# A POOL wait in an attention and expert kernel: the fourth pair of a batch's scatters waits for the next step's k products

## The chip, the cores and the metric
The kernel runs on one core of one Trainium2 chip. The metric is the device time of one execution in microseconds (us). Three runs of the kernel before took 375.43, 376.45 and 379.18 us, a median of 376.45 us. A profiled execution of its own gives the trace.

## The reference
Eight batches of 256 tokens with 256 features. Cross attention with 4 heads to 256 context rows of 192 features, then a feed-forward layer with a shared expert and the best 4 of 32 experts for each token:

```python
x = x + _L0_xattn_ref(_layernorm(x), ctx_768, Wq, Wk, Wv, Wo, bo)
x = x + _L0_ffn_ref(_layernorm(x), gw, gb, w1, b1, w3, b3, w2, b2, sw1, sb1, sw3, sb3, sw2, sb2)
# attention: softmax((q Wq^T)(kv Wk^T)^T / 8) (kv Wv^T) Wo^T + bo
# gate: softmax over 32 experts, best 4 of 8 groups kept, then the best 4 experts (weights, indices)
# expert e: silu(x w1 + b1) * (x w3 + b3) @ w2 + b2, times the token's weight for e; summed over experts
# shared: silu(x sw1 + sb1) * (x sw3 + sb3) @ sw2 + sb2
```

## The kernel before
Each engine has its own program in a fixed order, written by hand, and the engines meet at semaphores. The work has three phases.

The first is the attention phase, a loop over batches, called steps. In its step b, PE runs (`step` in the tensor block, L1068): `proj_q(b+1)`, `proj_k(b+1)` and `proj_v(b+1)`, the projections for the next batch; the transposes of the probabilities, `probs_T(b, 0)`, the ranks of batch b-2, `probs_T(b, 1)`; `norm2_T(b-1)`, which transposes the normalized rows of the batch before; attention and gate, the scores of the next batch; and last `project(b)`, the output projection in two halves of 128 rows each. `proj_k` and `proj_v` record their matmuls under the helper's line L93, 12 for k and then 12 for v. The semaphore `k_psum` rises by one with each batch's k products, `proj_psum` by one with each half of a projection, `pT_psum` by one with each half of the probabilities' transposes.

DVE's step b begins with `norm2(b-1)` (L1408): the residual (L1406), the statistics, a reciprocal root in small instructions, between them the routing of batch b-2, and then L1461, which writes the normalized rows into `xn2[:, par]`, one of two buffers that alternate from batch to batch. The buffer holds 128 token rows twice, with 320 words each: 256 features, the expert weights and the row numbers. Before L1461 stands

```python
if not isinstance(b, int) or b >= 2:
    dve.wait_ge(scattered, 16 * TPB * TOPK * (b - 1))
    dve.wait_ge(s["cw_kept"], b - 1)
```

so the buffer is written again only when all 8 scatters of the batch that used it before have landed (each adds 16 to `scattered`), and when POOL has copied its weights. Behind L1461 DVE ranks the tokens of batch b-2 (L1367 to L1386), frees the ranks' PSUM bank at L1373, on which `norm2_T` waits too, and ends with the slots at L1386, which release POOL.

POOL's step b scatters batch b-2 (`scatter`, L601): 8 indirect DMAs (L614), each of which sends 128 rows of `xn2` to rows of the DRAM tensor `dispatch`, in four pairs, and then the copy into `cw` (L617). The first pair waits for the slots and for the batch before to have landed. Each further pair waits for a semaphore that the caller names (`paced`). POOL executes in order, so a pair that waits holds all that is behind it.

SP's loop waits for the v products of a step, then loads the context of a later batch, a part of the expert weights (L453, 1.5 MB) and padding rows, three times; after the loop it waits for the last v products and loads 2.3 MB of weights (L475). All these share the core's DMA engines with POOL's scatters; the profile calls SP's queue q1 and POOL's q0.

The second phase finishes the shared expert; the third runs 128-row tiles of `dispatch` through the experts and adds up the shares. The change does not touch them.

Of the kernel before, what the change touches and what calls it, by code (L numbers as in the profile page):

```python
# [16 lines left out]
BATCHES, LQ, D = 8, 256, 256  # L17
# [3 lines left out]
TPB = LQ // P  # L21
# [155 lines left out]
def build(nc, a, out):  # L177
    with ExitStack() as ctx:
# [346 lines left out]
        def _(pool):  # L525
# [23 lines left out]
            def count(dst, pattern, base, step):  # L549
                return pool.iota(dst, pattern=pattern, base=base, channel_multiplier=step, allow_small_or_imprecise_dtypes=True)  # L550
# [50 lines left out]
            def scatter(b, par, paced=()):  # L601

                last, nth, counts = 16 * TPB * TOPK * b, b + 1, [v for _, v in paced]
                if not isinstance(b, int):
                    last, nth, *counts = (pool.snap(pool.to_reg(v), min_val=1) for v in (last, nth, *counts))
                wait_apart(pool, s["slots_ready"], nth)
                if not isinstance(b, int) or b >= 1:
                    pool.wait_ge(scattered, last)
                for j in range(TPB):
                    for k in range(TOPK):  # L610
                        pair = j * TOPK // 2 + k // 2
                        if paced and pair >= 1 and k % 2 == 0:
                            wait_apart(pool, s[paced[pair - 1][0]], counts[pair - 1])
                        pool.indirect_dma_start(  # L614
                            dispatch, bass.IndirectOffsetOnAxis(ap=slot_now[:, par, j * TOPK + k:j * TOPK + k + 1], axis=0),
                            xn2[:, par, j, :], None).then_inc(scattered, 16)
                pool.tensor_copy(cw[:, ds(TPB * b, TPB), 0:EXPERTS], xn2[:, par, :, D:D + EXPERTS]).then_inc(s["cw_kept"], 1)  # L617

            def step(b, par, tail2):
                if tail2:  # L620
                    last_one = isinstance(b, int) and b == BATCHES - 1
                    scatter(b - 2, par, (("att_psum", TPB * (b + 1)),
                                         ("proj_psum", TPB * b + 1) if last_one else ("scores_psum", TPB * (b + 2)),
                                         ("proj_psum", TPB * (b + 1) if last_one else TPB * b + 1)))

            step(0, 0, False)
            pool.wait_ge(s["weights_rounded"], 2)
            rest(sw13_low[:, :, :], sw13, sw13_high[:, :, :], "weights_split")
# [1067 lines left out]
```

## Time and profile before
| | |
|---|---|
| median of 3 runs | 376.45 us |
| profiled execution | 375.62 us, span 373.9 us |
| busy share of the span | PE 87%, PEld 76%, DVE 72%, ACT 51%, POOL 46% |
| granted TensorE clock, mean | 0.958 of full speed |
| scatters into `dispatch` (L614) | 64, 62.7 us in all, 980 ns each |
| DMA traffic | 68.96 MB, mean 184 GB/s |

Times in the trace count from the start of the span. Busy shares are means over phases with different limits, so a stage is read from its own rows: a timeline row gives the start and the duration of an instruction, in brackets how long its engine was idle before it and what released it. The chain of waits follows the work that ended last back from release to release. A DMA's issue is an instruction of the issuing engine; its packets move later, and its landing is when its semaphore has risen in full.

### The profile page before, as it was taken

To read this page: it belongs to the slowest core of one execution; us is meant where nothing else is said; L and a number is where in the kernel's file an instruction comes from. 1 tells how busy PE (TensorE), PEld (TensorE's weight loads), DVE (VectorE), ACT (ScalarE), POOL (GpSimd) and SP (SyncE) were. 2 spreads that over 40 slices of the span, in tenths; PEclk is the share of its full clock that TensorE was granted. 3 is DMA by queue.
4 is the path that set the end of the run, shared out by engine and by line. 5 is a ranking of instruction groups with operands and counts; after the bars stand their busy time and mean duration, and the time that the engine had idled before them with its cause. 6 is when DMAs were issued, how large, how long until landed. Compare 5 with 4: busy or idle time off the path is not lost.

```text
span 373.9 us, 9872 instructions
## 1 busy us (share of the span) xinstructions
PE 323.7 (87%) x2356; PEld 282.8 (76%) x2357; DVE 270.1 (72%) x910; ACT 189.8 (51%) x622; POOL 171.4 (46%) x202
## 2 busy tenths in 40 slices
PE   2999999999999998999899999999999999985000
PEld 2798988879788877877787798898989898974000
DVE  4598596969696967797986476666767676755585
ACT  2485666757575835626212465566656565642000
POOL 4613003534444353485544056666666576665200
PEclk9999999999999999999989999999999999999555
DMA  6898618392921461121242455665665565647898
GB/s 168 280 389 336 196 65 285 120 308 97 308 88 70 163 241 64 70 73 70 72 136 90 125 158 179 189 189 176 189 189 190 155 207 175 193 150 249 298 375 303
DMA packets 33766, 68.96 MB, mean 184 GB/s; under 512 B 5323, under 2 KB 26092, under 8 KB 32076
## 3 DMA queue, kind: packets, MB, share of 16 engines
q1 hardware_dynamic: 26348, 46.95, 38.9%
q0 software_dynamic: 6960, 21.11, 15.6%
q10 hardware_dynamic: 432, 0.59, 0.6%
q8 instruction: 11, 0.18, 0.2%
q14 instruction: 15, 0.12, 0.1%
HBM read 39.87 MB, written 28.77 MB: 184 GB/s over the span
## 4 chain that ended last, share of the span: by engine, by line
PE 51%; DVE 16%; DMA 10%; issue 8%; ACT 4%; SPq 4%; ACTq 2%; POOL 1%; DVEq 1%; POOLq 0%
PE psS L1166 8%; PE psF L961 5%; PE psF L1166 5%; PE psS L1155 4%; PE psF L1175 4%; DMA xn2T_all<-dispatch 4%; PE psF L93 3%; PE psS L93 3%; DVE nmax L1232 2%; DMA w<-shares 2%; SPq L123 2%; PE psF L1065 2%; PE psS L940 2%; PE psG L1000 2%; PE psG L1175 2%
## 5 line engine op out<-in xcount | busy, mean ns | idle before, releaser
L657 POOL DMA_INDIRECT shares<-xn2T_all,e_number x81 | 84.8, 1047 | 60.5 <-issue 24.8
L614 POOL DMA_INDIRECT dispatch<-work,slot_now x64 | 62.7, 980 | 94.5 <-issue 41.3
L1166 PE MATMUL psS<-work,arena 128*128 128x128 f32 x432 | 57.1, 275 | 0.0
L1166 PEld LDWEIGHTS psS<-work,arena 128*128 128x128 f32 x432 | 52.6, 192 | 0.1
L861 ACT ACTIVATE work<-psS 128x256 f32<-128x256 f32 x81 | 31.0, 384 | 18.3 <-PE psS L1155 14.6
L1626 DVE SCALAR_TENSOR_TENSOR work<-psS,b,work 128x128 f32<-128x128 f32 x54 | 19.0, 351 | 28.4 <-ACT work L872 28.4
L1629 DVE COPY arena<-w 128x512 f32 x81 | 35.1, 434 | 2.0 <-issue 2.0
L1155 PE MATMUL psS<-ident,xn2T_all 128*128 128x128 f32 x162 | 31.5, 277 | 4.0 <-DMA xn2T_all<-dispatch 2.9
L1175 PE MATMUL psF<-w,work 128*128 x108 | 32.4, 382 | 0.8 <-DVE work L1626 0.8
L1155 PEld LDWEIGHTS psS<-ident,xn2T_all 128*128 128x128 f32 x162 | 21.4, 141 | 15.4 <-DMA xn2T_all<-dispatch 6.1
L872 ACT ACTIVATE work<-psS,b 128x128 f32<-128x128 f32 x54 | 19.9, 368 | 23.9 <-PE psS L1166 23.0
L720 ACT ACTIVATE arena<-psS,nmax 128x256 f32<-128x256 f32 x64 | 29.3, 485 | 4.2 <-DVE nmax L1232 4.2
L961 PE MATMUL psF<-arena 128*128 128x64 f32 x256 | 31.0, 275 | 0.2 <-ACT arena L732 0.2
L961 PEld LDWEIGHTS psF<-arena 128*128 128x128 f32 x256 | 29.8, 192 | 0.5 <-ACT arena L732 0.5
L1166 PE MATMUL psF<-work,arena 128*128 128x128 f32 x216 | 28.5, 275 | 0.0
L1166 PEld LDWEIGHTS psF<-work,arena 128*128 128x128 f32 x216 | 26.3, 192 | 0.1
L1634 DVE TENSOR_SCALAR xn2T_all<-psF,work 128x256 f32<-128x256 f32 x54 | 25.8, 477 | 0.3 <-PE psF L1175 0.3
L1232 DVE TENSOR_REDUCE nmax<-psS 128x4 f32<-128x1024 f32 x16 | 19.0, 1216 | 3.8 <-PE psS L940 3.8
L806 ACT ACTIVATE hs_ctx<-psS,sb 128x256 f32<-128x256 f32 x15 | 7.0, 477 | 26.6 <-PE psS L93 20.8
L1626 DVE SCALAR_TENSOR_TENSOR work<-psF,b,work 128x128 f32<-128x128 f32 x27 | 9.5, 351 | 14.9 <-ACT work L872 13.6
L1647 DVE TENSOR_TENSOR x<-w,x 128x2048 f32<-128x2048 f32 x6 | 13.8, 2292 | 8.0 <-DMA w<-shares 8.0
L940 PE MATMUL psS<-arena 64*128 64x256 f32 x128 | 18.2, 402 | 0.7 <-ACT arena L705 0.7
(227 smaller groups left out, 788.2 us busy)
## 6 DMA issues: line engine op xcount, KB each, us to landing
xn2T_all<-dispatch SPq DMA_DIRECT2D x81, 160.0 KB, 2.3
w<-in_w SPq DMA_DIRECT2D x6, 1536.0 KB, 8.5
w<-shares SPq DMA_DIRECT2D x6, 1024.0 KB, 7.4
dispatch<-padding SPq DMA_DIRECT2D x8, 640.0 KB
w<-in_w SPq DMA_DIRECT2D x1, 2304.0 KB, 8.0
x<-in_x SPq DMA_DIRECT2D x1, 1536.0 KB, 6.7
w<-shares SPq DMA_DIRECT2D x3, 512.0 KB, 10.9
out<-x SPq DMA_DIRECT2D x3, 512.0 KB, 3.4
```

The costliest lines, as they stand in the source:

```text
L614: pool.indirect_dma_start(dispatch, bass.IndirectOffsetOnAxis(ap=slot_now[:, par, j * TOPK + k:j * TOPK + k + 1], axis=0), xn2[:, par, j, ...
L657: pool.indirect_dma_start(shares, bass.IndirectOffsetOnAxis(ap=e_number[:, u:u + 1], axis=0), e_y[:, u, :], None).then_inc(added[u], 16)
L720: ins = act.activation(probs[:, j, hp, :], psS[:, 2 * j + hp // 2, (hp % 2) * LQ:(hp % 2 + 1) * LQ], ACT.Exp, bias=nmax[:, j, hp:hp + 1], ...
L861: act.activation(e_xT[:, (u + 2) % 3], psS[:, u % 2, 0:D].rearrange("p (k q) -> p k q", k=KD), ACT.Copy).then_inc(s["exT_ready"], 1)
L961: ins = pe.matmul(psF[:, 2 - j, h * HD:(h + 1) * HD], pT[:, j, t, hp, :], v_sb[:, par, t, h * HD:(h + 1) * HD], start=(t == 0), stop=(t == 1))
L1155: ins = pe.transpose(psS[:, u % 2, k * P:(k + 1) * P], e_x[:, r, k * P:(k + 1) * P], ident[:, :])
L1166: ins = pe.matmul(hidden_bank(u)[:, m * P:(m + 1) * P], e_w13k[:, u % UNROLL, k, m * INTER:(m + 1) * INTER], e_xT[:, u % 3, k, :], start=( ...
L1175: pe.matmul(y_bank(u + 1), e_mT[:, (u + 1) % 3, :], w[:, ds(tile_experts.of(u, -2), 1), W13:].rearrange("p a n -> p (a n)"), start=True, s ...
L1232: dve.tensor_reduce(nmax[:, j, :], psS[:, 2 * j:2 * j + 2, :].rearrange("p a (c n) -> p a c n", c=2), X, ALU.max, negate=True).then_inc(s[ ...
L1626: dve.scalar_tensor_tensor(e_mT[:, (u + 2) % 3, :], hidden_bank(u + 2)[:, P:2 * P], b13[:, 1, ds(tile_experts.of(u, -1), 1)], e_g[:, (u + ...
L1629: dve.tensor_copy(e_w13[:, (u + 2) % UNROLL, :], w[:, ds(tile_experts.of(u, 2), 1), 0:W13].rearrange("p a n -> p (a n)")).then_inc(s["ew_r ...
L1634: dve.tensor_scalar(e_y[:, r, :], y_bank(u), e_meta[:, r:r + 1], None, ALU.mult).then_inc(ey_ready[r], 1)
```

## The change
The fourth pair of the scatters waits for another semaphore. Before, in all steps but the last it waited for the first half of the projection of the same PE step b (`proj_psum` at 2b + 1). Now, in steps 2 to 5, it waits for the k products of PE's step b + 1 (`k_psum` at b + 3), and in step 6 for the first half of the probabilities' transposes of step 7 (`pT_psum` at 15), as that step has no k products. In step 7 nothing changes.

```diff
                     last_one = isinstance(b, int) and b == BATCHES - 1
                     scatter(b - 2, par, (("att_psum", TPB * (b + 1)),
                                          ("proj_psum", TPB * b + 1) if last_one else ("scores_psum", TPB * (b + 2)),
-                                         ("proj_psum", TPB * (b + 1) if last_one else TPB * b + 1)))
+                                         ("proj_psum", TPB * (b + 1)) if last_one else
+                                         ("pT_psum", TPB * (BATCHES - 1) + 1) if isinstance(b, int) else ("k_psum", b + 3)))
```

No instruction changes its place on its engine. On POOL, in the body of the loop, the eight scatters of one step stood as follows, with their waits (`dispatch<-work,slot_now` is L614):

```order
L614 DMA dispatch<-work,slot_now 69888x320 [waits scattered,slots_ready,consts]
L614 DMA dispatch<-work,slot_now 69888x320
L614 DMA dispatch<-work,slot_now 69888x320 [waits att_psum,consts]
L614 DMA dispatch<-work,slot_now 69888x320
L614 DMA dispatch<-work,slot_now 69888x320 [waits scores_psum,consts]
L614 DMA dispatch<-work,slot_now 69888x320
L614 DMA dispatch<-work,slot_now 69888x320 [waits proj_psum,consts]
L614 DMA dispatch<-work,slot_now 69888x320
```

and stand now:

```order
L614 DMA dispatch<-work,slot_now 69888x320 [waits scattered,slots_ready,consts]
L614 DMA dispatch<-work,slot_now 69888x320
L614 DMA dispatch<-work,slot_now 69888x320 [waits att_psum,consts]
L614 DMA dispatch<-work,slot_now 69888x320
L614 DMA dispatch<-work,slot_now 69888x320 [waits scores_psum,consts]
L614 DMA dispatch<-work,slot_now 69888x320
L614 DMA dispatch<-work,slot_now 69888x320 [waits k_psum,consts]
L614 DMA dispatch<-work,slot_now 69888x320
```

Only the seventh row's wait differs; the copy into `cw` and the next step's scatters stay behind it.

## Rows read from the trace of the kernel before
**Rows 1.** The page: the chain that ended last, by engine.
```profile
PE 51%; DVE 16%; DMA 10%; issue 8%; ACT 4%; SPq 4%; ACTq 2%; POOL 1%; DVEq 1%; POOLq 0%
```
**Rows 2.** Chain of waits in time, step 6: start us, us, what.
```profile
122.92 0.33 DVE x L1406
...
129.60 0.14 DVE work L1373
129.74 0.04 issue
129.79 0.66 PE psG L991 x4
```
**Rows 3.** DVE timeline, steps 3 to 7: start us, us, instruction, idle and releaser.
```profile
75.19 0.73 DVE L1461 TENSOR_SCALAR work<-x,mv,rstd 128x256 f32 x2 [0.43 <-DMA dispatch<-work,slot_now]
...
92.98 0.74 DVE L1461 TENSOR_SCALAR work<-x,mv,rstd 128x256 f32 x2 [0.21 <-DVE rstd L1228]
...
110.85 0.74 DVE L1461 TENSOR_SCALAR work<-x,mv,rstd 128x256 f32 x2 [0.20 <-DVE rstd L1228]
...
128.51 0.74 DVE L1461 TENSOR_SCALAR work<-x,mv,rstd 128x256 f32<-128x256 f32 x2
...
146.86 0.22 DVE L1367 TENSOR_TENSOR rowof<-psG,base 128x64 f32<-128x64 f32 x1 [0.51 <-PE psG L1015]
```
**Rows 4.** Chain of waits in time, step 3.
```profile
70.74 4.43 DMA dispatch<-work,slot_now
```
**Rows 5.** POOL timeline: last scatter of step 5, first pair of 6, released pair of 7.
```profile
124.67 0.96 POOL L614 DMA_INDIRECT dispatch<-work,slot_now  x1 [0.30 <-issue]
...
131.56 0.98 POOL L614 DMA_INDIRECT dispatch<-work,slot_now  x1 [5.69 <-DVE slot_now L1386]
...
158.73 0.96 POOL L614 DMA_INDIRECT dispatch<-work,slot_now  x1 [3.08 <-PE psF L982]
```
**Rows 6.** PE: last k product of steps 3 to 6; chain pieces in steps 7.
```profile
71.64 0.28 PE L93 MATMUL psF<-ctx_high,wk_low 96*128 96x256 f32 x1
...
89.91 0.28 PE L93 MATMUL psF<-ctx_high,wk_low 96*128 96x256 f32 x1
...
107.77 0.28 PE L93 MATMUL psF<-ctx_high,wk_low 96*128 96x256 f32 x1
...
125.63 0.28 PE L93 MATMUL psF<-ctx_high,wk_low 96*128 96x256 f32 x1
...
140.96 1.06 PE psS L948 x8
...
157.08 0.86 PE psF L982 x4
```
**Rows 7.** POOL's scatters of the expert phase (L657, 81 of them), issue to landing.
```profile
DMA to landing us min/median/max: 2.4/2.9/7.4
```
**Rows 8.** SP timeline: the weight loads of steps 3 and 6.
```profile
74.34 0.42 SPq L453 DMA_DIRECT2D w<-in_w  x1
...
127.39 0.36 SPq L475 DMA_DIRECT2D w<-in_w  x1
```
**Rows 9.** Queues from 132.6 to 134.5 us: packets, MB, share; no other queue.
```profile
q1 hardware_dynamic: 38, 0.70, 86.8%
```
**Rows 10.** Queues from 134.5 to 136.1 us.
```profile
q0 software_dynamic: 96, 0.33, 59.4%
```
**Rows 11.** DMA issues of steps 3 and 6: KB, median us to landing.
```profile
w<-in_w SPq DMA_DIRECT2D x1, 1536.0 KB, 7.3
...
w<-in_w SPq DMA_DIRECT2D x1, 2304.0 KB, 8.0
```
**Rows 12.** Busy time by stretch: PE, PEld, DVE, ACT, POOL; then granted clock, DMA.
```profile
184.00:185.50 1.50, 0.25 (x2) 0.04 (x2) 1.40 (x6) 0.00 (x0) 0.00 (x0) 1.00 0.00 0
185.50:188.90 3.40, 3.40 (x23) 3.40 (x24) 3.27 (x10) 0.00 (x0) 0.00 (x0) 0.50 0.54 155
```
**Rows 13.** DVE timeline of step 2: first residual and L1461.
```profile
51.07 0.41 DVE L1406 TENSOR_TENSOR x<-psF,x 128x256 f32 x1
...
56.84 0.74 DVE L1461 TENSOR_SCALAR work<-x,mv,rstd 128x256 f32 x2 [0.21 <-DVE rstd L1228]
```

## The prediction, made before the run
> **What bounds the kernel now.** I read the page first (spans, chain by engine), then the chain of waits of the attention phase in order of time, then the DVE, POOL, PE and SP timelines of its steps, and last the traffic by queue. On the page the chain that ended last lies on PE for 51% and on DVE for 16% [rows 1]; POOL, which the change touches, has 1%. A step of the attention phase takes 110.85 − 92.98 = 17.9 us [rows 3], and there the chain alternates: from the residual at 122.92 it stays on DVE up to the second normalization, and PE, which executes in order, stands at `norm2_T` until DVE's L1373 is done, then goes on at 129.79 [rows 2]. So a delay on DVE ahead of that point is a delay of the step.
>
> Just there DVE waits for POOL: L1458 lets the normalized rows be written (L1461) only when every scatter of the batch that last used that half of `xn2` has landed. In step 3 this wait is already the last to end: L1461 sat idle 0.43 us, released by the scatter's DMA [rows 3], and the chain goes back through 4.43 us of that DMA from the issue at 70.74 [rows 4]. In steps 4 to 6 there is no such idle, at most 0.2 us behind DVE itself [rows 3]. The kernel before has no more slack here than a microsecond or so.
>
> **The change, part by part.** No instruction is added or moved within its engine; one wait of POOL's takes another semaphore. It acts in POOL's steps 2 to 6, five times. Behind the waiting pair POOL has the copy into `cw` and the next step's scatters; neither is wanted by anyone before the landing is, so what counts is the landing of the pair's second scatter, which DVE's step 3 to 7 needs at L1461.
>
> *When the pair goes out.* Now the last scatter of a step is issued at 124.67, ahead of the end of the k products [rows 5, 6]. The new wait ends with the last k product of the next PE step. Call its end K: the last start plus 0.28, so 71.92, 90.19, 108.05 and 125.91 in steps 3 to 6 [rows 6]. From the end of a PE product to POOL's released issue the trace has 158.73 − (157.08 + 0.86) = 0.79 us [rows 5, 6]; the next scatter starts 0.96 + 0.30 = 1.26 later [rows 5]. So the pair's second issue starts at K + 2.05 and ends at K + 3.01.
>
> *When it lands, with the DMA free.* No landing is printed for most of these scatters. The nearest row is POOL's other scatter of rows, least 2.4 us from its issue, median 2.9, most 7.4 [rows 7]; the one landing on the chain took 4.43 [rows 4]. In step 5 SP issues no load (its loop is over, the next is that of step 6), so I take the least: 108.05 + 2.05 + 2.4 = 112.50 against L1461 at 110.85 now [rows 3]: **+1.65**. Ends for it: 2.4 and 4.43, so 1.65 to 3.68.
>
> *When it lands behind SP's loads.* SP waits for the v products, which follow the k products directly, and issues a large load of expert weights: at 74.34 in step 3, 2.42 after K (step 4 has the same code), and at 127.39 in step 6, 1.48 after K [rows 6, 8]. These take 7.3 and 8.0 us to land [rows 11]. Now the scatter that meets this load is the first pair of the next batch. In step 6 its first was issued at 131.56 for 0.98 us, its second 1.29 later [rows 5], and from 132.6 to 134.5 the software queue q0 moves no packet at all, only q1, the load [rows 9]; from 134.5 on q0's 96 packets, two scatters, all go [rows 10]. So a scatter issued after a load stands behind the whole load. Today nobody waits for that pair. The change sends the pair that DVE does wait for into the same place: in step 6 its second scatter ends its issue at 128.92, 1.5 us after the load's issue began; in step 3 at 74.93, against the end of the load's issue at 74.34 + 0.42 = 74.76 [rows 8]: behind it, but by 0.17 us only. I take it to stand behind in all three, since it needs the last of its packets on every DMA engine. Then it lands with the load, at the earliest: step 3 at 74.34 + 7.3 = 81.64 against 75.19, **+6.45**; step 4 at 90.19 + 2.42 + 7.3 = 99.91 against 92.98, **+6.93**; step 6 at 127.39 + 8.0 = 135.39 against 128.51, **+6.88**. Bounds of each: from a free landing (2.05 + 2.9 after K, so 1.68, 2.16 and 2.35) to some 0.8 us more than the above for its own packets after the load's (those of two scatters took 1.6 us [rows 10]).
>
> The Trainium skill speaks against this pile-up: its page DMA: Bandwidth & Descriptors, section Queues, rings and completion order, says that each DMA engine takes turns between the queues that have work, packet by packet, so that a scatter would slip in between. By that rule the three terms would be the small ones. The trace does not agree: with a scatter issued, 1.9 us passed with no packet of q0 against 38 of q1 [rows 9].
>
> *Step 7.* There the wait is for the first probability transposes of the last step, 140.96 + 1.06 = 142.02 [rows 6]. Landing: 142.02 + 2.05 + 2.4 = 146.47; the two L1461 take 0.73, ending 147.20. The next DVE instruction starts at 146.86 now, after 0.51 us of waiting for PE [rows 3], so only **+0.34** remains.
>
> *Does the delay pass through?* PE waits for L1373 at `norm2_T` already now (0.05 us behind it) [rows 2], attention and everything after it stand behind in order, and the next step's k products, and with them the next release, move along. I count each delay in full: 6.45 + 6.93 + 1.65 + 6.88 + 0.34 = 22.25 us.
>
> *The clock.* With the pair late, PE stands idle some 7 us in steps 3, 4 and 6. In this trace PE was granted full speed from 184.0 to 185.5 while it did 0.25 us of work, and then 0.50, the 1.2 GHz level, for 3.4 us in which it was fully busy [rows 12]. 3.4 us at half speed does 1.7 us of work, so I take 1.7 us for each of the three long stalls, 5.1 in all. Ends: nothing, or 1.7 also in step 5, where PE would stand under 2 us.
>
> Sum: 22.25 + 5.1 = 27.35 us. The profiled execution took 375.62 us (span 373.9), so 403.0; it lies 0.8 under the median of the three runs, 376.45.
>
> *What it could give back.* With the pair gone from the stretch of residual and statistics, DVE could run faster there, if POOL's issue slowed it. Step 2 has no scatter running: residual to L1461 is 56.84 − 51.07 = 5.77 us [rows 13]; step 6 with both scatters in it takes 128.51 − 122.92 = 5.59 [rows 2, 3]. Nothing to gain.
>
> **Rivals.**
> A, the forecast: the pair stands behind the load in steps 3, 4 and 6: 403. Its own range is 396 (most of the clock's cost missing and some engines' packets ahead) to 409 (0.8 more in three places, 2.0 in step 5, and 1.7 for a fourth fall of the clock). 0.74.
>
> B, it slips in front of the load in steps 3 and 4, where the two issues are 0.17 us apart, and not in step 6: 1.68 + 2.16 + 1.65 + 6.88 + 0.34 = 12.71, and one clock term of 1.7: 390. For it: the small distance, which jitter can turn. Against: one late DMA engine is enough. 0.12.
>
> C, the queues take turns after all, so each landing is a common 2.9: 1.68 + 2.16 + 1.65 + 2.35 + 0.34 = 8.18 us, 384; up to 391 should the clock fall in four stalls of 2 us. For it: the scatters of the later phase land in a median of 2.9 beside other loads [rows 7]. Against: the empty stretch of q0 [rows 9]. 0.08.
> This is what the Trainium skill's rule, named above, would give.
>
> D, not slower: the landing is covered. It decides at K + 2.60 (128.51 − 125.91): a landing earlier than that leaves L1461 where it is, and then the time is 375.6, or 375.2 where the 0.43 us of step 3 go too. The least that the rows allow is K + 4.45, so this needs a release and a landing faster by almost 2 us than any seen. To this case also belongs that the wait does nothing: with the count of a step earlier it would have been met already. But the count b + 3 is reached by `proj_k(b + 2)`, which PE's step b + 1 runs. 0.06, of which 0.01 faster by over 1%, for a gain that no row shows.
>
> **The numbers.** 403 us is the time of A, the likeliest. From 389 to 409 the range takes in A with its bounds and B, 0.86 less the tails; C and D stay outside. The three runs before lie within 1% of each other, which is about what a measurement can tell here. Slower by over 1% are A, B and C, 0.94; within 1% the rest of D, 0.05; faster 0.01.
>
> **What the profile after would show.** POOL's fourth pair of steps 2 to 5 idle until PE's L93 and issued 0.8 us after it; L1461 idle in steps 3, 4 and 6 for 6 to 7 us, released by the DMA of `dispatch`, and 1.5 to 2 us in step 5; the same gap on PE ahead of `norm2_T`; q0 silent while the load is under way; a granted clock of 0.50 after the gaps; and the later phases unchanged but shifted. I am wrong on the size if q0's packets run between those of the load, and on the sign only if L1461 shows no wait for the scatter.

## The result, and the profile after

The changed kernel took 421.24 us (median of 10 runs, 419.56 to 425.22), the kernel before 376.24 us (10 runs): a ratio of 1.1188, 95% interval 1.1146 to 1.1230. It is 45 us slower. Forecast were 27 us and 403.0, with a range up to 409. The profiled execution took 421.14 us (span 419.4 against 373.9, mean granted clock 0.89 against 0.958).

From the page of the kernel after, the chain that ended last by engine, and the costliest waits of PE and DVE on one another and on the DMA (us in total, times, longest):

```profile
PE 59%; DMA 15%; DVE 8%; issue 7%; SPq 4%; ACT 3%; ACTq 1%; POOL 1%; POOLq 0%; DVEq 0%
```
```profile
DVE work L1462 <- DMA dispatch<-work,slot_now: 27.4, 5, 8.4
PE psG L992 <- DVE work L1374: 26.8, 6, 7.8
```

Both engines now stand still for the same 27 us, one behind the other; PE's and the DMA's shares of the chain have grown against [rows 1]. But 27 is not 45. The DVE timeline of steps 3 to 7 (L1462 is L1461 of before, one line lower) shows where each microsecond was added:

```profile
82.91 0.73 DVE L1462 TENSOR_SCALAR work<-x,mv,rstd 128x256 f32 x2 [7.25 <-DMA dispatch<-work,slot_now]
114.56 0.74 DVE L1462 TENSOR_SCALAR work<-x,mv,rstd 128x256 f32 x2 [8.37 <-DMA dispatch<-work,slot_now]
140.26 0.74 DVE L1462 TENSOR_SCALAR work<-x,mv,rstd 128x256 f32 x2 [2.82 <-DMA dispatch<-work,slot_now]
169.79 0.74 DVE L1462 TENSOR_SCALAR work<-x,mv,rstd 128x256 f32<-128x256 f32 x2 [8.28 <-DMA dispatch<-work,slot_now]
192.48 0.73 DVE L1462 TENSOR_SCALAR work<-x,mv,rstd 128x256 f32<-128x256 f32 x2 [0.72 <-DMA dispatch<-work,slot_now]
```

Before, these stood at 75.19, 92.98, 110.85 and 128.51 [rows 3], and the one of step 7 at 145.61. In step 2, ahead of the first wait, the profile after is 0.92 us later (57.76 against 56.84 [rows 13]), so 0.92 is the start of the account. "Wait" is the idle time of the rows above, less what stood there before:

```
step   later than before   growth   wait added   rest
 2            0.92
 3            7.72           6.80      6.82       -0.02
 4           21.58          13.86      8.16        5.70
 5           29.41           7.83      2.62        5.21
 6           41.28          11.87      8.28        3.59
 7           46.87           5.59      0.72        4.87
sum                         45.95     26.60       19.35
```

The rest lies between one L1462 and the next, where the forecast had only its 5.1 us for the clock. The busy time by stretch (columns as in [rows 12]) names it:

```profile
81.56:98.63 17.07, 14.44 (x64) 12.44 (x64) 8.05 (x32) 3.93 (x10) 4.34 (x4) 0.50 0.25 91
98.63:112.28 13.65, 9.51 (x74) 8.66 (x72) 6.63 (x33) 7.96 (x22) 4.08 (x5) 1.00 0.43 134
112.28:129.35 17.07, 13.43 (x60) 12.08 (x62) 8.09 (x32) 3.93 (x10) 4.34 (x4) 0.50 0.27 102
143.00:153.24 10.24, 10.24 (x47) 8.97 (x48) 5.44 (x22) 2.94 (x9) 4.32 (x4) 0.50 0.13 48
166.90:183.96 17.06, 12.89 (x58) 11.62 (x60) 7.54 (x31) 2.09 (x7) 3.87 (x4) 0.50 0.19 77
```

Four stretches, one at each of the first four waits, ran at a granted clock of 0.50, the 1.2 GHz level: 61.4 us in all. The kernel before has none in the attention phase; its one stretch of 3.4 us [rows 12] comes later, and the kernel after has that one too (from 231.75 to 235.16). In the third of the four PE is busy for the whole 10.24 us, and still at 0.50. The chain of waits of step 3 shows both costs in one place (start us, us, what):

```profile
74.89 7.99 DMA dispatch<-work,slot_now
...
84.19 1.11 PE psG L992 x4
85.30 3.31 PE psF L962 x16
```

The scatter lands 7.99 us after its issue, and PE's work behind the stall takes longer. The same two pieces of the kernel before, from its step 3:

```profile
76.47 0.66 PE psG L991 x4
77.13 1.73 PE psF L961 x16
```

Followed on, the chain lies on PE for seven pieces in a row, which take 14.58 us after and 7.94 before, 6.64 us more; 5.70 of them are left in the account at the next L1462. The pieces from 98.77 on, where the clock is back, take what they took before (0.59 us for the first).

**How the landing came so late.** POOL's and SP's timelines of step 3, and the queues from 76.4 to 78.4 and from 78.4 to 82.6 us:

```profile
73.63 0.96 POOL L614 DMA_INDIRECT dispatch<-work,slot_now  x1 [3.54 <-PE psF L93]
74.89 0.96 POOL L614 DMA_INDIRECT dispatch<-work,slot_now  x1 [0.30 <-issue]
```
```profile
75.26 0.43 SPq L453 DMA_DIRECT2D w<-in_w  x1
```
```profile
q1 hardware_dynamic: 118, 0.43, 90.2%
```
```profile
q1 hardware_dynamic: 202, 1.32, 83.3%
q0 software_dynamic: 48, 0.16, 9.6%
```

The second scatter's issue ends at 75.85, that of the load at 75.69. From 76.4 on two microseconds pass in which no packet of q0 moves, then q0's 48 packets come among 202 of q1's. The scatter landed at 82.88, the load (8.4 us from its issue) at 83.66: not strictly behind it, but near its end. In step 5, with no load, packets of q0 move 1.5 us after the issue's start (issue at 136.49, first packet at 138.02), so 76.4 is when those of step 3 were due; and the chain shows 2.48 us to the landing:

```profile
137.76 2.48 DMA dispatch<-work,slot_now
```

### The profile page after: what moved, and what is told of

The parts are those of the page before. It is cut to its first block, busy times and chain, and to the rows that moved or that the text cites. A ratio compares the mean times of both kernels' runs of the same rounds, so it can differ in the third digit from the quotient of the medians.

```text
span 419.4 us, 9870 instructions
## 1 busy us (share of the span) xinstructions
PE 347.7 (83%) x2356; PEld 304.4 (73%) x2357; DVE 271.1 (65%) x910; ACT 189.6 (45%) x622; POOL 172.2 (41%) x202
## 4 chain that ended last, share of the span: by engine, by line
PE 59%; DMA 15%; DVE 8%; issue 7%; SPq 4%; ACT 3%; ACTq 1%; POOL 1%; POOLq 0%; DVEq 0%
PE psF L962 9%; PE psS L1167 7%; DMA dispatch<-work,slot_now 7%; PE psS L941 5%; PE psF L93 4%; PE psF L1167 4%; PE psS L1156 3%; PE psF L1176 3%; DMA xn2T_all<-dispatch 3%; PE psF L897 3%; PE psS L93 3%; PE psF L983 2%; PE psG L1001 2%; DMA w<-shares 2%; SPq L123 2%
## 5 line engine op out<-in xcount | busy, mean ns | idle before, releaser
L614 POOL DMA_INDIRECT dispatch<-work,slot_now x64 | 63.9, 998 | 138.7 <-DVE slot_now L1387 44.8
L962 PE MATMUL psF<-arena 128*128 128x64 f32 x256 | 43.3, 342 | 0.2 <-ACT arena L733 0.2
L962 PEld LDWEIGHTS psF<-arena 128*128 128x128 f32 x256 | 42.1, 257 | 0.5 <-ACT arena L733 0.5
L992 PE MATMUL psG<-ident,work 128*128 128x128 f32 x32 | 6.6, 340 | 26.8 <-DVE work L1374 26.8
L1635 DVE TENSOR_SCALAR xn2T_all<-psF,work 128x256 f32<-128x256 f32 x54 | 25.7, 477 | 0.3 <-PE psF L1176 0.3
L1233 DVE TENSOR_REDUCE nmax<-psS 128x4 f32<-128x1024 f32 x16 | 19.4, 1219 | 8.7 <-PE psS L941 8.7
L992 PEld LDWEIGHTS psG<-ident,work 128*128 128x128 f32 x32 | 4.3, 169 | 28.5 <-DVE work L1374 19.4
L941 PE MATMUL psS<-arena 64*128 64x256 f32 x128 | 23.7, 499 | 0.7 <-ACT arena L706 0.7
L1462 DVE TENSOR_SCALAR work<-x,mv,rstd 128x256 f32<-128x256 f32 (+1 forms) x16 | 5.9, 411 | 27.7 <-DMA dispatch<-work,slot_now 27.4
```

Of the source, the lines that this page charges most:

```text
L614: pool.indirect_dma_start(dispatch, bass.IndirectOffsetOnAxis(ap=slot_now[:, par, j * TOPK + k:j * TOPK + k + 1], axis=0), xn2[:, par, j, ...
L941: ins = pe.matmul(psS[:, 2 * j + h % 2, (h // 2) * LQ:(h // 2 + 1) * LQ], qT[r:r + HD, h // 2, j * P:(j + 1) * P], kT[r:r + HD, h // 2, :] ...
L962: ins = pe.matmul(psF[:, 2 - j, h * HD:(h + 1) * HD], pT[:, j, t, hp, :], v_sb[:, par, t, h * HD:(h + 1) * HD], start=(t == 0), stop=(t == 1))
L1635: dve.tensor_scalar(e_y[:, r, :], y_bank(u), e_meta[:, r:r + 1], None, ALU.mult).then_inc(ey_ready[r], 1)
```

## The experiments

Two causes were to be separated: the landing behind SP's load (about 26 us) and the low clock behind the stalls (about 19). The theory was that both count and that they add up; the rival, that the clock's stretches are harmless in length because DVE or the DMA sets the pace there, and that the 45 us come from later releases alone. All kernels start from the changed one unless said.

### Filler products in the stall

PE's loop is written out, and PE multiplies the identity with a resident weight tile, into a PSUM bank that is free at that time and whose content nobody reads, ahead of `norm2_T` of steps 3 to 6.

```diff
+            def fill(b, n):
+                if n:
+                    pe.wait_ge(s["q_ready"], b + 2)
+                for _ in range(n):
+                    pe.matmul(psF[:, 2, 0:LQ], ident[:, :], wq[:, 0, :], start=True, stop=True)
...
+                fill(b, {3: 32, 4: 32, 5: 8, 6: 32}.get(b, 0))
                 if tail:
                     norm2_T(b - 1, 1 - par)
```

> The changed kernel with PE kept at work during its stalls: in steps 3, 4 and 6 32 extra matmuls of 128x256, in step 5 8 of them, stand between the probability transposes and norm2_T (the loop on PE is written out for it); their results are overwritten and not used. Theory (the waits at L1462 cost 26.6 us more, and the other 18 us of the loss are PE at the 1.2 GHz level for some 61 us after the stalls): the waits stay at 7 to 8 us in steps 3, 4 and 6, the granted clock stays at 1.00 through the attention phase, and the time falls by about 18 us to 403 (400 to 406). Rival (the steps got longer through DMA or through DVE and ACT, and the clock is a side effect): 421 or more. Rival of my prediction (a stall costs 1.7 us of clock, 5.1 in all): 416.

This run, e1, took 419.87 us, ratio 1.1121 (1.1041 to 1.1201): a miss, by my own sizing. PE's timeline of step 3:

```profile
75.77 13.98 PE L1073 MATMUL psF<-work,ident 128*128 128x256 f32 x64
89.58 0.60 PE L992 MATMUL psG<-ident,work 128*128 128x128 f32 x4
```

The 32 products took 13.98 us (each f32 product is two entries of the trace), the stall is 7. DVE's L1469 stood at 82.13 there, so some 6 us of each long filling lay on the path, three times, which would be about the 18 us that the clock should give back; the clock itself was 1.00 throughout the attention phase. The same with half as many, {3: 16, 4: 16, 5: 4, 6: 16}:

> As e1, with extra matmuls that fit into the stalls: 16 in steps 3, 4 and 6 and 4 in step 5 (in e1 the 32 took 13.98 us and held norm2_T back by 6 us after DVE had released it, which hid the effect). Theory (waits for the landing 25 to 27 us, PE at the 1.2 GHz level for the rest): granted clock 1.00 through the attention phase, waits at L1461's counterpart 7 to 8 us as in the changed kernel, time 401 (398 to 405). Rival (the clock costs 5 us): 416. Rival (the clock costs nothing): 421.

This run, e5, took 401.87 us, ratio 1.0700 (1.0624 to 1.0777), as expected. Three rows: the wait of step 3, PE in step 3, and busy time by stretch:

```profile
82.36 0.73 DVE L1469 TENSOR_SCALAR work<-x,mv,rstd 128x256 f32 x2 [7.30 <-DMA dispatch<-work,slot_now]
```
```profile
75.73 7.07 PE L1073 MATMUL psF<-work,ident 128*128 128x256 f32 x32
83.64 0.66 PE L992 MATMUL psG<-ident,work 128*128 128x128 f32 x4 [0.84 <-DVE work L1381]
```
```profile
82.00:98.00 16.00, 15.16 (x109) 12.81 (x108) 12.58 (x56) 9.20 (x29) 5.86 (x6) 1.00 0.27 98
98.00:184.00 86.00, 81.09 (x573) 70.59 (x572) 54.04 (x242) 41.86 (x111) 30.92 (x35) 1.00 0.32 114
```

The waits of L1469 are all still there (7.30, 7.62, 1.92, 7.76, 1.14, 25.7 us), the clock stays at 1.00, and the transposes take 0.66 again. The span is 400.1: 26.2 over before, 19.3 under the change. So 25.7 us of waiting cost 26.2 us, and the clock cost 19.3 (19.4 by the medians, 421.24 and 401.87). This agrees with the 26.60 and 19.35 of the account, and the rival is out.

**The control.** PE's loop written out as in these two, without a filler:

```diff
-            with pe.Fori(MID[0] // 2, MID[1] // 2) as i:
+            for i in range(MID[0] // 2, MID[1] // 2):
```

> Control of e1 and e5: the changed kernel with PE's loop written out and no extra matmuls. Theory: 421 (418 to 424), clock and waits as in the changed kernel. Rival (writing out the loop itself changes the time): off by more than 1%.

420.84 us, ratio 1.1207 (1.1137 to 1.1278), the same 0.50 stretches: the written-out loop changes nothing.

### SP's loads held back

SP's loop issues six loads of weights (three passes of two batches), and a last one follows it. From the third on, SP now waits for the normalized rows of the same step of DVE too; its loads counted 4 to 7 in the loop fall in the steps 1 to 4 of the other engines, the last one in step 6, and none of them can be ahead of the scatter any more. For this SP's loop is written out.

```diff
-            with sp.Fori(1, BATCHES // 2) as i:
+            for i in range(1, BATCHES // 2):
...
                     sp.wait_ge(s["v_psum"], 2 * i + (u - 1))
+                    if 2 * i + u >= 4:
+                        sp.wait_ge(s["xn2_ready"], TPB * (2 * i + u - 3))
...
             sp.wait_ge(s["v_psum"], BATCHES)
+            sp.wait_ge(s["xn2_ready"], TPB * (BATCHES - 2))
```

> The changed kernel with SP's loads held back: in steps 1 to 4 and 6 SP waits, besides the v products, for the normalized rows of that step, so that no load is issued ahead of the pair that DVE waits for. Theory (the pair stands behind the load in the DMA engines): the waits at L1462 in steps 3, 4 and 6 fall from 7.3, 8.4 and 8.3 us to the 2 to 3 us that step 5 shows without a load; with four stalls of this kind, each followed by the clock cost that step 5 shows (3.6 us), 376.2 + 4 x 2.6 + 0.7 + 4 x 3.6 = 402 (397 to 406). Rival (the landing is slow by itself and the load is beside the point): waits of 7 to 8 us and 421.

This run, e2, took 403.27 us, ratio 1.0714 (1.0616 to 1.0812), as expected. The four runs lie far apart, from 398.31 us at a mean granted clock of 0.917 to 407.85 at 0.893; the profile is of the fastest. The waits, the first of them, and one of the stretches at the low clock:

```profile
DVE work L1465 <- DMA dispatch<-work,slot_now: 10.5, 5, 3.0
```
```profile
77.84 0.73 DVE L1465 TENSOR_SCALAR work<-x,mv,rstd 128x256 f32 x2 [2.02 <-DMA dispatch<-work,slot_now]
```
```profile
125.86:136.10 10.24, 10.24 (x47) 8.97 (x47) 5.46 (x22) 2.95 (x9) 4.34 (x4) 0.50 0.13 48
```

Taking the load away shortens the landing of step 3 from 7.99 to 2.78 us and the waits from 27.4 to 10.5, which shows the load's part. But in steps 4 to 6 the clock still fell, for 13.65, 10.24 and 10.24 us, behind stalls of PE of 2.24, 2.18 and 2.29 us. In step 3, behind the longest of the four, 2.47 us, it stayed at 1.00: the length of the stall alone does not decide.

**Both together**: the loads held back, and fillers {3: 3, 4: 3, 5: 4, 6: 4}.

> e2's loads held back and 3 or 4 extra matmuls in each of the four stalls. Theory (landing and clock are the two causes and add up): waits of 2 to 3 us in steps 3 to 6, no clock at the 1.2 GHz level in the attention phase, 376 + 4 x 2.2 + 0.7 = 386 (384 to 390). Rival (the extra matmuls do not keep the clock up in so short a gap): 397 to 403 as e2.

385.10 us, ratio 1.0237 (1.0168 to 1.0307). The waits, the fillers of step 3, and the clock from 60 to 180 us:

```profile
DVE work L1472 <- DMA dispatch<-work,slot_now: 9.0, 5, 2.1
```
```profile
75.45 1.46 PE L1076 MATMUL psF<-work,ident 128*128 128x256 f32 x6
```
```profile
60.00:180.00 120.00, 114.54 (x826) 97.65 (x824) 91.20 (x393) 64.68 (x176) 53.04 (x59) 1.00 0.41 145
```

So 14 products, of which the three of step 3 took 1.46 us, bring back 12.3 us of span (396.5 to 384.2), of which 1.5 are shorter waits. That is against the fastest run without them; by the medians, 403.27 and 385.10, it is 18.2. What remains, 10.3 us over before, are the waits that the new semaphore costs with the DMA free and the clock high.

**The control**: the same holding back in the kernel before.

> The kernel before with the held-back loads alone: SP's loads of steps 4 to 7 and the last one wait for the normalized rows, as in the change with loads held back. Theory: holding them back costs nothing by itself, so what that kernel lost against before belongs to the new POOL wait: 376.2 (375 to 378). Rival: the later loads come late for the steps or phases behind them, over 380.

376.25 us, ratio 1.0011 (0.9982 to 1.0041): the later loads and SP's written-out loop cost nothing by themselves.

### Other semaphores for the same pair

The q products of the next step, which come right ahead of the k products, in place of these:

```diff
-  ("pT_psum", TPB * (BATCHES - 1) + 1) if isinstance(b, int) else ("k_psum", b + 3)))
+  ("pT_psum", TPB * (BATCHES - 1) + 1) if isinstance(b, int) else ("q_psum", b + 3)))
```

> The same pair released by the next step's q products instead of its k products, some 1.6 us earlier (step 6 as in the changed kernel). Theory (what counts is the order with SP's load and the landing against L1462): the pair's second issue ends ahead of the loads of steps 3, 4 and 6 and lands about K + 2.8, near the point where DVE needs it, so 376 to 380. Rival (any wait for a product of the next step costs, through POOL's late start): 395 to 421.

378.50 us, ratio 1.0032 (0.9993 to 1.0071), no measurable change. POOL, SP and DVE in step 3:

```profile
73.20 0.96 POOL L614 DMA_INDIRECT dispatch<-work,slot_now  x1 [0.30 <-issue]
```
```profile
75.08 0.42 SPq L453 DMA_DIRECT2D w<-in_w  x1
```
```profile
76.05 0.73 DVE L1462 TENSOR_SCALAR work<-x,mv,rstd 128x256 f32 x2 [0.32 <-DMA dispatch<-work,slot_now]
```

The second scatter goes out 1.69 us earlier than in the change, its issue ends 0.92 us before the load's begins, and it lands in time. These 1.7 us divide a kernel like before from one that is 45 us slower.

The old wait in the loop, the new one only in step 6 (which acts in DVE's step 7):

```diff
-  ("pT_psum", TPB * (BATCHES - 1) + 1) if isinstance(b, int) else ("k_psum", b + 3)))
+  ("pT_psum", TPB * (BATCHES - 1) + 1) if isinstance(b, int) else ("proj_psum", TPB * b + 1)))
```

> One part of the change alone: in step 6 the pair waits for the first transposes of step 7; in the loop it waits for the first half of the projection, as before. Theory: a wait of 0.7 us at L1462 in step 7 of which little remains, 376 to 378, so all of the loss is the loop's. Rival (the last of the five places has its share of the 45 us): 380 or more.

377.58 us, ratio 1.0056 (1.0022 to 1.0090). L1462 of step 7 waits 1.13 us; the ratio makes 2.1 us of it, from 0.8 to 3.4.

### Fillers behind the stall

To see what brings the clock back: the change, with 10 fillers in each of steps 3 to 6 right behind `norm2_T` instead of ahead of it.

```diff
                 if tail:
                     norm2_T(b - 1, 1 - par)
+                fill(b, {3: 10, 4: 10, 5: 10, 6: 10}.get(b, 0))
```

> The changed kernel with the stalls left as they are and 10 extra matmuls of 128x256 behind norm2_T in steps 3 to 6 instead, on the path. Theory (after a stall it is the kind of work that keeps the clock low: in the kernel before dense matmuls brought it back in 3.4 us): the stretches at 0.50 shrink from 10 to 17 us to 3.4 to 7 us each; time about 376 + 27 + 4 x (4.4 + 1.7 to 3.4) = 427 to 434. Rival (the length of the stretch does not depend on what PE does in it): stretches of 10 to 17 us, and above 440.

A single run: 425.54 us, a little under the expected 427 to 434. PE of step 3, and the stretches:

```profile
84.36 1.11 PE L992 MATMUL psG<-ident,work 128*128 128x128 f32 x4 [7.71 <-DVE work L1381]
85.27 6.18 PE L1073 MATMUL psF<-work,ident 128*128 128x256 f32 x20
```
```profile
78.46:88.70 10.24, 4.34 (x13) 3.62 (x14) 2.28 (x10) 1.11 (x2) 1.94 (x2) 0.50 0.59 221
88.70:102.00 13.30, 13.30 (x92) 11.40 (x91) 7.28 (x25) 4.94 (x16) 3.92 (x4) 1.00 0.14 49
```

PE goes on at 84.36 and has 1.00 again at 88.70, 4.3 us later; in the change it goes on at 84.19 and has it at 98.63, 14.4 us later. In steps 4 and 6 it is 4.2 and 3.5 us here against 13.4 and 12.9 in the change. The low stretches last 10.24, 6.83 and 6.83 us, much of it in the stall itself, so by length the first of them is no shorter than the rival allows; it is the part behind the restart that shrinks. In step 5, with a stall of 2.17 us in both, the clock does not fall here at all. The two differ in what PE runs there: back-to-back products of 256 columns, or attention's, of 32 to 128 columns, and the scores' 256 columns over 64 rows. Which property of the products counts is not shown. The fillers' own time lies on the path and takes more than the clock gives back.

### A version to beat the kernel before

The one stretch at 0.50 of the kernel before within its matmul phases [rows 12] begins behind a gap of PE. Three fillers into that gap, on the kernel before:

```diff
                 if c == 3:
+                    for _ in range(3):
+                        pe.matmul(psF[:, 2, 0:LQ], ident[:, :], wq[:, 0, :], start=True, stop=True)
                     ranks(last)
```

> The kernel before, with three products of the identity and a resident weight tile (128x256 f32, result never read) on TensorE ahead of the last batch's ranking, where TensorE was idle 1.25 us and the only stretch at a granted clock of 0.50 of the kernel before begins (185.5 to 188.9). If that gap is what lets the clock fall, the 3.4 us stretch goes and gives back at most the 1.7 us that it cost, less what the fillers delay: 374.6 (373.5 to 376.5), granted clock 1.00 through that stretch. Rival: the stretch stays or only moves, 376.2 as before, or up to 0.7 us more by the fillers' own time.

374.95 us against 375.94, ratio 0.9984 (0.9953 to 1.0015). The clock did as expected:

```profile
184.50:186.00 1.50, 1.50 (x7) 1.06 (x7) 1.36 (x6) 0.00 (x0) 0.07 (x1) 1.00 0.00 0
186.00:189.00 3.00, 3.00 (x31) 2.82 (x30) 2.90 (x8) 0.48 (x1) 0.00 (x0) 1.00 0.35 70
```

but a gain of a microsecond cannot be told from none in these runs. No version that is measurably faster than before was found.

## Why the prediction was wrong

**The bound** was right: DVE waits at L1462 for the landed scatter, and PE stands behind DVE (27.4 and 26.8 us).

**When the pair goes out** was right. The k products of step 3 end at 72.86, the second scatter starts at 74.89: K + 2.03 for a forecast of K + 2.05.

**The free landing** was right: 2.48 us in step 5 (2.4), and with the clock held at 1.00 a wait of 1.92 against +1.65.

**Behind the loads** it was right in kind and short by a little: waits added of 6.82, 8.16 and 8.28 us in steps 3, 4 and 6 against 6.45, 6.93 and 6.88. I let the scatter land with the load of before; now the loads themselves take 8.4, 8.0 and 8.6 us instead of 7.3 and 8.0 [rows 11], and the scatters land 0.8, 0.3 and 0.2 us ahead of them. That it would be so late was more than [rows 9, 10] could show. The first scatter there, issued at 131.56, was not due to move before 133.1, by the 1.5 us that step 5 shows without a load; it moved from 134.5, so the load held it back by 1.5 us, and the second scatter hardly at all. Here the forecast had some luck. Rival B fell though the issues end 0.16 us apart, as forecast: in all three steps the scatter was late. Rival C, the turns of the queues, fell as well: the waits would have been about 2 us each. By the rule of the Trainium skill (DMA: Bandwidth & Descriptors, Queues, rings and completion order) each DMA engine alternates between the queues packet by packet; that page counts about 9 to 17 descriptors as one packet. The trace has 118 packets of q1 and none of q0 from 76.4 to 78.4, then both mixed. The prediction took the profile's packets for the page's, which no row shows, so these counts neither confirm the rule nor refute it; why q0 stands back stays open.

**Step 7** was small as forecast: L1462 waits 0.72 us there (1.13 where the clock was high). The forecast had a wait of 146.47 − 145.61 = 0.86, of which 0.34 was to pass through.

**Passing through in full** was right: with the clock held up, 25.7 us of waits made 26.2 us of span. The sum of these terms was forecast at 22.25 and is 26.6: 4.4 us of the miss.

**The clock** is the step that failed: "I take 1.7 us for each of the three long stalls, 5.1 in all". Measured are 19.3 us, between the change and the same with fillers in the stalls, so 14.2 us of the miss. (The two make 18.6; the span grew by 45.5, 18.2 more than forecast: the late start of 0.92 us and what the phases behind step 7 gave back make the difference of 0.4.) Both parts of the term were wrong. The count: there were four falls, since the stall of step 5, 2.17 us of PE, also brought one. And the length: I took the 3.4 us of [rows 12] for what a fall lasts. In most of those 3.4 us PE ran products of 256 columns back to back. The stretches behind the attention stalls lasted 10.2 to 17.1 us, though PE was busy 10.24 of 10.24 us in one of them, and cost 3.6 to 5.7 us each. The bounds of the term (none to 6.8) had the same fault, so the range ended at 409. The runs show that fillers in the stall prevent the fall, and, in a single run, that ten products of 256 columns behind it are followed by the full clock 3.5 to 4.3 us after the restart. Why one stall of 2 us brings a fall and another does not, and what exactly PE must run for the clock to return, is left open: no run varied the products one property at a time.

**Rival D** was excluded by the first row of the DVE timeline. And nothing was given back, as forecast: with the clock high the span grew by all of the waits.

## What to carry to other kernels

A transfer that someone waits for should be issued ahead of a large load on the same DMA engines, and the margin is read from the two issues in the timeline: here 1.7 us of a semaphore's place separate no loss from 45 us. A stall of TensorE costs its length and, behind it, whatever the low clock does to the products that run next; read that price from a fall ahead of the same products, not from a fall elsewhere in the kernel, and where no such fall is in the trace, leave the range open upwards. Where a stall could not be removed, a few products without a reader inside it, no longer than the stall, got that second part back here.

## What was not expected of the hardware

- Stalls of PE of 2.2 to 2.3 us (step 5, and three of four in the kernel with the loads held back) were followed by 10 to 14 us at 0.50, one of 2.47 us was not; 3 or 4 filler products in each prevented that and were worth 12.3 us of span or more.
- In step 5 the clock fell at 143.00, 1.5 us after PE had gone on (141.54).
- PE, by the profile busy without a break for 10.24 us, stayed at 0.50 throughout.
- A scatter whose issue began between 0.4 us ahead of a large load's and 0.6 us behind it took 7.8 to 8.0 us to land, against 2.5 to 2.8 alone; in step 3 its first packets moved at 78.46, 2 us later than due.
